# Looking 6 pairs ahead instead of 16 in the second gather of a graph layer with experts

### What is the reference?

```python
def _L0_gnn_ref(x, W, edge_row, edge_col, edge_val):
    h = jnp.einsum('nd,od->no', x, W)
    msgs = edge_val[:, None] * h[edge_col]
    return jax.ops.segment_sum(msgs, edge_row, num_segments=N_NODES)   # 6250

x = x + _L0_gnn_ref(_layernorm(x, axis=-1), L0_gnn_W, src, dst, edge_weight)
x = x + _L0_ffn_ref(_layernorm(x, axis=-1)[None], ...)[0]
```

### What was edited?

POOL's wait for a free place in the ring now asks for 10 more used pairs than before, so that it may be at most 6 pairs ahead of PE and not 16. The last ring is taken out of the loop and keeps the old wait; for that the number of the last ring is computed once and read by POOL. Everything fetched, and its order, stays the same.

```diff
--- before.py
+++ after.py
@@ -145,6 +145,7 @@
 
         quad_i = sb("quad_i", [1, NW + 1], i32)
         rings_i = sb("rings_i", [1, 1], i32)
+        last_ring_i = sb("last_ring_i", [1, 1], i32)
 
         soon_i = sb("soon_i", [1, 2], i32)
 
@@ -384,6 +385,7 @@
 
 
         PR = GR // 2
+        AHEAD = 6
         hbuf = sb("hbuf", [P, 1 + PR, 2, D], fp32)
         ix = sb("ix", [P, GR], i32)
         marks = sb("marks", [P, 2, GR], fp32)
@@ -460,16 +462,20 @@
 
         def gather_gpsimd(pool):
             pool.wait_ge(tables_ready, FBLK + 1)
-            def body(i):
+            def body(i, ahead):
                 for j in range(PR):
                     if j % (PR // 2) == 0:
                         pool.wait_ge(ix_set, i * 2 + (j // (PR // 2) + 1))
-                    await_turn(pool, used, i, PR, j + 1)
+                    await_turn(pool, used, i, PR, j + 1 + PR - ahead)
                     pool.sem_inc(pool_steps, 1)
                     for k in range(2):
                         pool.indirect_dma_start(hbuf[:, 1 + j, k, :], None, xn_dram,
                                                 bass.IndirectOffsetOnAxis(ap=ix[:, 2 * j + k:2 * j + k + 1], axis=0)).then_inc(xn_gathered[j], 16)
-            ring_turns(pool, body)
+            last = pool.value_load(last_ring_i[0:1, 0:1], min_val=2, max_val=TT // GR - 1)
+            body(0, AHEAD)
+            with pool.Fori(1, last) as i:
+                body(i, AHEAD)
+            body(last, PR)
 
         def gather_vector(dve):
             v = nc.vector
@@ -1035,6 +1041,7 @@
                     v.scalar_tensor_tensor(rings_i[:], soon_i[:, 1:2], 1.0, rings_i[:], ALU.add, ALU.max)
                     link(v.tensor_scalar(last_i[:], last_i[:], 2, None, ALU.arith_shift_right))
                     v.tensor_scalar(quad_i[:, 1:NW + 1], last_i[:], 2.0, 1.0, ALU.mult, ALU.add)
+                    v.tensor_scalar(last_ring_i[:], rings_i[:], -1.0, None, ALU.add)
 
                 def pairs_of(n, pairs):
                     step = 2 if n >= FIRST_BATCHES else pairs
```

### What did one profiled run look like?

How to read it: one execution, slowest core, us unless ns; L and a number is a source line. 1 busy time by engine, 2 the same in 40 slices (tenths; PEclk the granted TensorE clock), 3 DMA queues, 4 the chain that set the end, 5 groups by cost and what they waited for, 6 DMA issues and landing times. The chain is left out here.

```text
span 2404.0 us, 33977 instructions
## 1 busy us (share of the span) xinstructions
PE 1508.3 (63%) x7875; PEld 1206.6 (50%) x7876; DVE 970.1 (40%) x2547; ACT 645.8 (27%) x1788; POOL 1204.3 (50%) x1170
## 2 busy tenths in 40 slices
PE   5256977564445565555565546464644799998975
PEld 3245866452334343333343434343433799897864
DVE  7995799472112222222222132121317333332338
ACT  5741266330000110101010100101015344443456
POOL 0045558786655555555555444545552355454434
PEclk9595589686668676877677767677876999999988
DMA  4112212224522222222222222222236222224346
GB/s 154 62 54 82 77 52 66 72 66 142 179 79 72 70 70 70 70 70 70 70 70 70 70 61 65 72 66 74 72 70 190 86 71 77 94 85 159 118 145 229
DMA packets 121466, 215.63 MB, mean 90 GB/s; under 512 B 21001, under 2 KB 82756, under 8 KB 121281
## 3 DMA queue, kind: packets, MB, share of 16 engines
q0 software_dynamic: 52864, 140.45, 19.9%
q1 hardware_dynamic: 53664, 56.14, 7.0%
q10 hardware_dynamic: 14880, 18.35, 2.3%
HBM read 172.32 MB, written 42.54 MB: 89 GB/s over the span
## 5 line engine op out<-in xcount | busy, mean ns | idle before, releaser
L470 POOL DMA_INDIRECT hbuf<-xn_rows,ix x640 | 614.9, 961 | 574.2 <-DVE ix L420 217.8
L549 PE MATMUL bank<-hbuf,picks 128*128 x1640 | 535.1, 477 | 549.8 <-SPq L458 274.4
L549 PEld LDWEIGHTS bank<-hbuf,picks 128*128 128x128 f32 x1640 | 363.6, 237 | 714.1 <-issue 660.4
L491 DVE TENSOR_SCALAR picks<-iota_two,marks 128x256 f32<-128x256 f32 x640 | 239.5, 420 | 920.6 <-remote 616.4
L737 POOL DMA_INDIRECT fbuf<-xn_rows,first_tables x196 | 230.1, 1174 | 130.0 <-PE bank L1261 66.9
L627 ACT ACTIVATE agg<-bank 128x256 f32<-128x256 f32 x49 | 18.8, 385 | 863.3 <-PE bank L549 565.5
L1845 PE MATMUL bank<-rowsT,w_sb 128*128 128x128 f32 x1744 | 216.3, 278 | 19.1 <-issue 19.1
L1845 PEld LDWEIGHTS bank<-rowsT,w_sb 128*128 128x128 f32 x1744 | 212.2, 193 | 31.0 <-issue 26.3
L1855 PE MATMUL bank<-w_sb,hT 128*128 128x256 f32 x872 | 209.2, 382 | 0.9 <-ACT hT L1803 0.6
L1781 POOL DMA_INDIRECT expert_out<-y_sb,to_i x112 | 111.4, 995 | 192.6 <-DVE y_sb L1890 188.0
L1279 PE MATMUL bank<-work 128*128 128x192 bf16 x1568 | 154.8, 254 | 75.2 <-DVE work L1067 57.1
(11 more groups left out here) (293 smaller groups left out, 1729.0 us busy)
## 6 DMA issues: line engine op xcount, KB each, us to landing
w_sb<-in_L_ffn_w_dram ACTq DMA_DIRECT2D x28, 512.0 KB
hbuf<-xn_rows,ix POOLq DMA_INDIRECT x640
first_sums<-x SPq DMA_DIRECT2D x49, 128.0 KB
first_sums_back<-first_sums SPq DMA_DIRECT2D x7, 896.0 KB
xn_rows<-xn SPq DMA_DIRECT2D x7, 896.0 KB, 4.6
x<-in_x_dram SPq DMA_DIRECT2D x6, 896.0 KB
ya<-expert_out SPq DMA_DIRECT2D x5, 896.0 KB, 5.3
yb<-expert_out SPq DMA_DIRECT2D x5, 896.0 KB, 7.2
```

The lines of the kernel that those rows point to most:

```text
L470: pool.indirect_dma_start(hbuf[:, 1 + j, k, :], None, xn_dram, bass.IndirectOffsetOnAxis(ap=ix[:, 2 * j + k:2 * j + k + 1], axis=0)).then_ ...
L491: s = v.tensor_scalar(picks[:, j % 2, k, :], iota_two[:], marks[:, 0, 2 * j + k:2 * j + k + 1], marks[:, 1, 2 * j + k:2 * j + k + 1], ALU. ...
L549: m = nc.tensor.matmul(bk[q][:, 0:D], picks[:, j, k, q * P:(q + 1) * P], hbuf[:, ds(place + j, 1), k, :].rearrange("p s d -> p (s d)"), st ...
```

### What were the times without the change?

| | |
|---|---|
| time, median of 3 runs | 2398.8 us (2397.54 to 2410.63) |
| profiled execution, own time | 2405.79 us |
| its span | 2404.0 us |
| PE busy | 1508.3 us, 63% |
| POOL busy | 1204.3 us, 50% |
| DVE busy | 970.1 us, 40% |
| ACT busy | 645.8 us, 27% |

### What did the forecast say?

The prediction saw no full engine in the second gather, but POOL's fetch bursts holding the others up. Shorter bursts and pauses were to give 40 us, the clock and stop-free cycles 20 us: 2340 us, range 2220 to 2425.

### What happened to the run time?

Run time went down by 7.9%.

The changed kernel takes 2214.3 us (2209.4 to 2218.8, 4 runs) beside 2404.7 us for the kernel before on the same chip: ratio 0.921, 95% interval 0.917 to 0.925, faster by 190 us. The profiled execution has a span of 2214.9 us.

A forecast was written before the change was run, and what follows sets the result against it.

The forecast's parts named there:

- a burst of fetches holds the other engines up until it ends: Second gather: POOL's burst of 16 issues, about 20 us, was read as holding the other engines up until its end.
- a landed one: Second gather: DVE idled 17.85 us and went on just after the burst, although its pair had landed in the burst before.
- a burst would end after 6 pairs, 15.1 us: Second gather: with 6 pairs ahead, a held-up PE stops POOL after 12 issues, 15.1 us, instead of 16 and 20.2 us.
- The pause after a burst, forecast at 6.4 us: POOL's stop between bursts: 4.2 us recovery plus some 2.2 us until PE has used one pair, where it was 9.5 us.
- 40 us: Second gather: gain over 304 pairs outside the last ring, at 3.58 us a pair against 3.71.
- The 20 us added for the clock and for cycles without a stop: Estimated extra gain: shorter stops give PE a little more of its clock and some cycles without a stop, 20 us.
- The way to the other side: If every burst brings a 9.5 us pause, 51 bursts cost 105 us more than 40; about 2500 us; slower 0.20 overall.
- the old burst of 16 issues: Second gather before: POOL sent half a ring, 8 pairs, in about 20 us; one stop was put to DVE's indices.
- the vanishing of the stops (near 2020 us): Second gather at POOL's own pace, 2.52 us a pair, 806 us for the stage; kernel near 2020 us, held unlikely.

### Why the prediction had the direction right and the size wrong

The main cause: POOL stood still less between its bursts of fetches. Its stops of over 1 us in the second gather sum to 379 us before and 193 us after, 186 us less, and the kernel is 190 us faster. Before, the 38 stops between two pairs (377.7 us, median 9.4 us) were waits for the indices that DVE rewrites. While POOL fetched half a ring in one burst, PE's increments of semaphores, by which the others learn that a pair has been used (multiplied), got held up. DVE builds a pair's selection matrices, the picks, once the pair two before it has been used, and in 25 of these stops it came back only 2.9 to 3.4 us after the last fetch; from there it worked on, pair by pair, to the place where it rewrites the indices. With at most 6 pairs ahead POOL stops earlier, for a used pair, and goes on as soon as the increments arrive (50 stops, 177.1 us). The indices have then long been there: one stop, 12.7 us, is left for them. PE, DVE and ACT do the same work in both.

- **That a burst of fetches holds the other engines up until it ends** was the basis of the forecast, and it held for the larger part. In the kernel before ACT started a step 15 us after the matmul that it waited for had ended by the record, 3.2 us after POOL's last fetch of the burst. DVE's picks that wait for a pair used 8 to 12 us into a burst started 13.2 us late in the median, and 0.24 us after it where the pair was used in the first 4 us. But of the increments followed here only PE's come late; SyncE sees DVE's within 1.2 us, mostly 0.03 us. What DVE waits for is a used pair, where the forecast spoke of a landed one. Of 73 late returns of DVE 28 came while POOL was still fetching. With 0.52 us of other work after every pair, look-ahead 16 and earlier indices, 4 of 311 picks started over 5 us late, where it was 90 in the kernel before, and the kernel took 2143.8 us beside 2374.2 us.
- **That a burst would end after 6 pairs, 15.1 us** held: 35 of 54 bursts had exactly 12 issues. It isn't the look-ahead alone that sets this length: with 4 pairs ahead 35 of 52 bursts had 12 issues too.
- **The pause after a burst, forecast at 6.4 us, is the term that failed.** It was put together from 4.2 us until PE comes back and 2.2 us until PE has used one more pair. The trace has 3.0 to 3.4 us for most, median 3.26 us. In 31 of the 50 stops for a used pair PE had used the pair that POOL needed before the stop began, and only the news of it was held up; when it came, POOL had room at once. In 22 stops PE came back within 0.7 us after POOL, and in 19 it was at work when the stop began, or had stood still for under 1 us. With a pause of 3.3 us the sum is 15.1 + 3.3 = 18.4 us for 6 pairs, 3.07 us a pair, and (3.71 - 3.07) x 304 pairs is 195 us, where the forecast had 40 us, and 190 us were measured. The measured mean of a pair is 3.12 us.
- **The 20 us added for the clock and for cycles without a stop** can't be told apart from the rest. The mean granted clock went from 0.76 to 0.82 in the stretch from 900 to 1100 us, while PE stood still less; PE's matmuls of the stage took 535.1 us before and 530.7 us after, so little of the gain is in their own duration.
- **The way to the other side, a pause of 9.5 us with every burst whatever its length,** didn't come. That length wasn't a price of a burst. It was some 3 us until PE's increments arrived, and then the time in which DVE made the picks of 2 to 6 pairs, until it had come to the place where it rewrites the indices.
- **What ended the old bursts was misread.** The forecast took the old burst of 16 issues as the same kind as the new one, only longer, and named the indices for one stop. They ended every stop of the kernel before: each ended 0.9 to 1.2 us after the copy of the indices, when the place in the ring had been free for 27 us or more, and POOL was never more than 10 pairs ahead. So the change did not shorten a look-ahead of 16 that was in use; it replaced the wait for the indices, 377.7 us, by one that ends sooner. Rewriting the indices in quarters and earlier, with the look-ahead left at 16, cut these waits by 91 us and the time by 88 us (2318.8 us, ratio 0.964). Three stops of 2.1 us a ring on top of that cut them to 108.7 us and gave 2218.5 us, ratio 0.935, with POOL 10.0 pairs ahead on average. So the short look-ahead in itself isn't needed for most of the gain; it is a way to make POOL stop before the increments have been held up for long.
- **That the range was put at 2220 to 2425 us** followed from the mis-sized pause. The result of 2214.3 us lies just under it. The forecast named the vanishing of the stops (near 2020 us) as unlikely. In the kernel with 0.52 us of work after each pair they did vanish, at 2143.8 us, with POOL needing 2.89 us a pair instead of 2.52 us; so the room below was taken too small.

The change made the hold-up less, and did not end it: 42 of 311 picks started over 5 us late after it, 90 before, and 6 over 10 us late, 52 before.

What stays open: which path it is that fills up while POOL fetches every 1.26 us and lets go some 3 us after it stops. The traces show that it isn't the landing of the fetches (2.5 us after the issue), and of the increments followed it hits only PE's. No run changed the size of a fetch or its number of rows, and none took the wait for indices away at the old pace and look-ahead, so how much the hold-up would cost by itself is not shown.

### What carries over to other kernels?

When the engines that wait for PE resume together a few us after another engine's burst of indirect fetches ends, the fetches are likely holding back PE's semaphore increments: compare the end of a matmul with the start of its only waiter, early and late in a burst. Then space the fetches or let the issuing engine stop early, and move any wait that comes on top of the release (here the rewriting of indices) out of its way. Before the depth of a ring is judged, look whether its places ever ran out: compare the restart of the fetching engine with each thing that it waits for, and not only with the name that the view gives. A forecast of such a stop should ask whether the condition of the restart is already met when the news of it arrives.

### What did the runs show of the hardware?

- Indirect fetches of 128 rows of 1 KB, issued by POOL every 1.26 us, hold up PE's semaphore increments. In the kernel before, 65% of the picks that wait for one start over 1 us late if PE's matmul ended 4 to 8 us into the burst, and 92% from 8 to 12 us, by up to 19 us. DVE most often goes on 2.9 to 3.4 us after the last fetch in the kernel before, 2.4 to 2.9 us after it in the changed one. DVE's own increments reach SyncE in 0.03 us (median) at the same time.
- The pace matters. With the indices rewritten earlier, 57 of 311 picks were over 5 us late at one fetch every 1.26 us within a burst, and 4 at one every 1.47 us on average with no stop longer than 1.1 us. With the indices as before it was 90 at one every 1.26 us, and 64 at one every 1.38 us.
- On POOL a tensor_scalar with constants over 128x768 float32 took 0.85 us, while a tensor_scalar with per-partition operands over 128x256 took 1.01 us elsewhere in the kernel; a tensor_tensor over 128x1024 of repeated rows took 1.9 us, and one with two full operands of that size 3.0 us. A pause built of such an instruction has to be measured first.
